# Shifted ranks in the planner, earlier weight loads and smaller SyncE jobs in a two-layer transformer kernel

## What was changed

It touches the planner's tables and the cutting of SP's jobs, no arithmetic:

- A table `LEAN` gives 19 kinds of jobs a constant bonus in ns (8 latent, 11 own). A positive one brings a job forward in rank.
- `WEIGHTS_AFTER` is 1: the weights' loads stand behind the second stack of the order.
- The job stack is cut in one job for each of the three parts (four DMAs each).
- Of spread, the write of the inverse to DRAM becomes a job of its own, in both phases and for the last latent unit.
- Estimates: SP's gather, spread and load_max, POOL's add; and step 1 of each quantization and tile_shift are marked as users of the shared port.

```diff
-WEIGHTS_AFTER = 2
+WEIGHTS_AFTER = 1
...
+LEAN = {
+    "latent": {"exp": -500, "from_piece": 15000, "high_w": 15000, "round": -4000, "scores": -500, "sums": -500, "turn_gu": 15000, "values": -8000},
+    "own": {"exp": 1000, "from_turn_k": -8000, "keep": 4000, "key": -1000, "piece": -2000, "query": 1000, "scores": 15000, "shift": 4000, "stats": 8000, "turn_h": 4000, "x_high": -4000},
+}
...
         self.once[key] = tuple(once)
+        kind = key[1] if key[1] != "from" else f"from_{key[2]}"
+        if kind in LEAN[key[0]]:
+            self.bonus[key] = LEAN[key[0]][kind]
...
-        p.job("stack", "SP", ("stack", c), 7200 if c else 3600, [("from", "query", c, DC - 1)] + ([...] if before >= 0 else []), lands=3400)
+        for m in range(len(att.pairs)):
+            p.job("stack", "SP", ("stack", c, m), 2560 if c else 1400, [("from", "query", c, DC - 1)] + ([...] if before >= 0 else []), lands=2400)
...
-                  [("round", n, k - 1) if k else ("load_weights",)] + (earlier("scale_w", n - 1) if k == 1 else []), port=k > 2)
+                  [("round", n, k - 1) if k else ("load_weights",)] + (earlier("scale_w", n - 1) if k == 1 else []), port=k > 2 or k == 1)
...
-        p.job("load_max", "SP", ("load_max", u), 1300, [("from", "turn", u)], lands=2000)
+        p.job("load_max", "SP", ("load_max", u), 1200, [("from", "turn", u)], lands=2400)
...
-                p.job("add", "POOL", ("add", pair, bank), 100 + 1.8 * att.cols(u, k2), [...] +
+                p.job("add", "POOL", ("add", pair, bank), 140 + 2.17 * att.cols(u, k2), [...] +
...
-                p.job("gather", "SP", ("gather", u), 2400, [("keep_sums", u)], lands=1800)
+                p.job("gather", "SP", ("gather", u), 2450, [("keep_sums", u)], lands=2400)
                 p.job("invert", "DVE", ("invert", u), 200, [("gather", u)])
-                p.job("gather", "SP", ("spread", u), 5000, [("invert", u)], lands=1800)
+                p.job("gather", "SP", ("write", u), 350, [("invert", u)], lands=2200)
+                p.job("gather", "SP", ("spread", u), 1750, [("write", u)], lands=2200)
...
-        p.job("load_max", "SP", ("load_max", u), 3000, [("from", "turn", u)])
+        p.job("load_max", "SP", ("load_max", u), 1200, [("from", "turn", u)], lands=2400)
...
-    job("DVE", ("tile_shift", t), 90, [("tile_rstd", t)] + earlier("center"))
+    job("DVE", ("tile_shift", t), 90, [("tile_rstd", t)] + earlier("center"), port=True)
...
-                for j, (qp, _) in enumerate(att.pairs):
-                    to = slice(32 * j, 32 * j + 32)
-                    for h in range(GH // 2 if c == 0 else GH):
-                        sp.dma_start(...).then_inc(stacked[c], 16)
+                for h in range(GH // 2 if c == 0 else GH):
+                    sp.dma_start(...).then_inc(stacked[c], 16)
...
-            elif op[0] == "spread":
+            elif op[0] == "write":
                 u = op[1]
                 sp.wait_ge(inverse_ready, u + 1)
                 sp.dma_start(inverse_dram[u]...).then_inc(inverse_out, 16)
+            elif op[0] == "spread":
+                u = op[1]
                 sp.wait_ge(inverse_out, 16 * (u + 1))
```

More of the change, by code:

```diff
@@ L406, in project @@
             p.job(f"project{c}_PE", "PE", ("query", c, m), 1720, [("from", "turn_x", c, DC - 1), ("from", "absorb", 0)], holds=True, early=True)
-            p.job(f"project{c}_ACT", "ACT", ("high_q", c, m), 600, [("query", c, m)] + earlier("stack", c - 2))
+            p.job(f"project{c}_ACT", "ACT", ("high_q", c, m), 600, [("query", c, m)] + earlier("stack", c - 2, len(att.pairs) - 1))
             p.job(f"project{c}_DVE", "DVE", ("from", "query", c, m), 710, [("high_q", c, m)], frees=("query", c, m))
@@ L429, in plan_latent @@
             p.job("stack_half", "ACT", ("stack_half", c), 3600, [("from", "query", c, DC - 1)], lands=3400)
-        p.job("stack", "SP", ("stack", c), 7200 if c else 3600, [("from", "query", c, DC - 1)] + ([("scores", *steps[last_step[before]], last_row)] if before >= 0 else []), lands=3400)
+        for m in range(len(att.pairs)):
+            p.job("stack", "SP", ("stack", c, m), 2560 if c else 1400, [("from", "query", c, DC - 1)] + ([("scores", *steps[last_step[before]], last_row)] if before >= 0 else []), lands=2400)
         if j == WEIGHTS_AFTER:
@@ L441, in plan_latent @@
         p.job("turn_w_PE", "PE", ("turn_gu", n), 440, [("scale_w", GU_PARTS - 1)], holds=True)
-        p.job("turn_w_ACT", "ACT", ("high_w", n), 600, [("turn_gu", n), ("stack", att.chunk_order[-1])])
+        p.job("turn_w_ACT", "ACT", ("high_w", n), 600, [("turn_gu", n), ("stack", att.chunk_order[-1], len(att.pairs) - 1)])
         p.job("turn_w_DVE", "DVE", ("from", "turn_gu", n), 710, [("high_w", n)], frees=("turn_gu", n))
@@ L450, in plan_latent @@
             w, masked = piece[4], piece[5]
-            p.job("piece", "PE", piece, max(120, w * 0.44), [("stack", c), ("stack_half", 0)] + [("stack_keys", k) for k in range(c + 1)], holds=True)
+            p.job("piece", "PE", piece, max(120, w * 0.44), [("stack", c, len(att.pairs) - 1), ("stack_half", 0)] + [("stack_keys", k) for k in range(c + 1)], holds=True)
             p.job("read", "DVE", ("from", *piece), 90 + 1.25 * w if masked else 75 + 1.02 * w, [piece] + ([("masks",)] if masked else []), frees=piece)
@@ L488, in plan_latent @@
             for bank in range(GH):
-                p.job("add", "POOL", ("add", pair, bank), 100 + 1.8 * att.cols(u, k2), [("exp", u, k, bank), ("exp", u, k2, bank)] +
+                p.job("add", "POOL", ("add", pair, bank), 140 + 2.17 * att.cols(u, k2), [("exp", u, k, bank), ("exp", u, k2, bank)] +
                       ([("sums", added[a - SUM_BUFFERS])] if a >= SUM_BUFFERS else []), port=True)
@@ L602, in plan_own @@
             p.job("keep", "ACT", ("keep", u), 500, [("values", pair)])
-            p.job("gather", "SP", ("gather", u), 3500, [("keep", u)])
+            p.job("gather", "SP", ("gather", u), 2450, [("keep", u)], lands=2400)
             p.job("invert", "DVE", ("invert", u), 200, [("gather", u)])
-            p.job("gather", "SP", ("spread", u), 6000, [("invert", u)])
+            p.job("gather", "SP", ("write", u), 350, [("invert", u)], lands=2200)
+            p.job("gather", "SP", ("spread", u), 1750, [("write", u)], lands=2200)
             p.job("divide", "POOL", ("divide", u), 1300, [("spread", u)], port=True)
@@ L664, in tile @@
         job("DVE", ("quant_x", t, k), (350, 100, 150, 350, 200, 200, 350, 350)[k], [("quant_x", t, k - 1) if k else ("center", t)] +
-            (earlier("scale_x") if k == 1 else []), port=k > 2)
+            (earlier("scale_x") if k == 1 else []), port=k > 2 or k == 1)
     job("POOL", ("scale_x", t), 600, [("quant_x", t, 7)] + earlier("turn_xq"), port=True)
@@ L680, in tile @@
         job("ACT" if k == 5 else "DVE", ("quant_h", t, k), (810, 100, 350, 810, 440, 650, 810, 810)[k], [("quant_h", t, k - 1) if k else ("from", "products", t, 2)] + padded +
-            (earlier("scale_h") if k == 1 else []), port=k > 2 and k != 5)
+            (earlier("scale_h") if k == 1 else []), port=k > 2 and k != 5 or k == 1)
     job("POOL", ("scale_h", t), 1400, [("quant_h", t, 7)] + earlier("turn_h", 1), port=True)
@@ L1087, in step @@
             if op[0] == "stack":
-                c = op[1]
+                _, c, j = op
+                qp, to = att.pairs[j][0], slice(32 * j, 32 * j + 32)
                 place = att.chunk_order.index(c)
```

12 lines of the change are left out of this document (7 added, 5 removed).

## What the kernel has to compute

```
x = x + attn_a(layernorm(x))    # 8 heads of 128, keys and values from a latent of 2 x 32, causal
x = x + ffn(layernorm(x))
x = x + attn_b(layernorm(x))    # 16 heads of 16, one key/value head, rope, biases, causal
x = x + ffn(layernorm(x))

def fp4_quant_dequant(x):       # blocks of 16: scale = max|x| / 6, values to 0, .5, 1, 1.5, 2, 3, 4, 6
...
def ffn(x):                     # w_gate, w_up: 704 x 256, w_down: 256 x 704
    gate = q(x) @ q(w_gate).T
    y = q(x) @ q(w_up).T
    return q(silu(gate) * y) @ q(w_down).T
```

## Baseline

| | us |
|---|---|
| median of 3 runs | 738.59 (735.37 to 740.08) |
| profiled execution | 738.56 |
| its span, slowest core (0) | 736.8 |
| spans of the 8 cores | 724.0 to 736.8 |
| PE, DVE, ACT, POOL busy | 697.6, 579.9, 387.9, 284.3 |
| mean granted TensorE clock, cores | 0.972 to 0.988 |

### Profiler output for the unedited kernel

One profiled execution on the slowest core, in us unless ns is written; L12 is line 12 of the kernel. 1 busy time (PEld: TensorE's weight loads), 2 busy tenths in 40 slices (PEclk: granted clock), 3 DMA queues, 4 the chain that ended last, 5 costly groups with the idle time before them and its releaser, 6 DMA issues.

```text
span 736.8 us, 13253 instructions; the slowest of 8 cores (724.0 to 736.8 us)
## 1 busy us (share of the span) xinstructions
PE 697.6 (95%) x4099; PEld 397.0 (54%) x4099; DVE 579.9 (79%) x1416; ACT 387.9 (53%) x779; POOL 284.3 (39%) x307
## 2 busy tenths in 40 slices
PE   8998999998999999999999999999989999999987
PEld 4455554555445444555766678787634333345654
DVE  2266688997999999899888879999858999734343
ACT  2342525632545665876676763554438507788511
POOL 4231018543766776665474563333131000001120
PEclk9898899997999999999999999999989999999998
DMA  8551044012000000000000003000000000000000
GB/s 239 126 131 23 3 101 135 2 40 63 16 1 2 2 16 2 3 15 1 9 10 1 2 3 81 5 1 0 21 10 3 17 16 1 1 1 16 10 29 7
DMA packets 22301, 21.48 MB, mean 29 GB/s; under 512 B 8634, under 2 KB 16828, under 8 KB 22204
## 3 DMA queue, kind: packets, MB, share of 16 engines
q1 hardware_dynamic: 20988, 18.28, 9.6%
q0 software_dynamic: 768, 1.57, 0.9%
q10 hardware_dynamic: 480, 0.79, 0.5%
HBM read 11.29 MB, written 0.62 MB: 16 GB/s over the span
## 4 chain that ended last, share of the span: by engine, by line
PE 57%; DVE 23%; issue 9%; ACT 6%; POOL 2%; DMA 2%; SPq 0%; POOLq 0%; ACTq 0%; DVEq 0%
PE ps_slot L1200 7%; DVE latent_piece_max L1533 7%; PE ps_scores L1246 6%; PE ps_out L1270 5%; PE ps_out L1934 4%; PE ps_slot L1997 4%; PE ps_slot L1978 3%; PE ps_scores L1914 3%; PE ps_slot L1888 3%; ACT probs L2036 2%; PE ps_sums L1293 2%; PE ps_scores L1978 2%; DVE ps_slot L1537 2%; PE ps_scores L1170 2%; PE ps_slot L1952 2%
## 5 line engine op out<-in xcount | busy, mean ns | idle before, releaser
L1387 ACT ACTIVATE probs<-ps_scores 128x512 f32<-128x512 f32 (+1 forms) x320 | 152.0, 537 | 120.6 <-PE ps_scores L1246 60.8
L1472 POOL TENSOR_TENSOR latent_both<-probs 128x512 f32<-128x512 f32 (+2 forms) x144 | 161.4, 1137 | 75.8 <-ACT probs L1387 72.2
L1533 DVE TENSOR_REDUCE latent_piece_max<-ps_slot 128x1 f32<-128x512 f32 x192 | 121.1, 680 | 14.5 <-PE ps_slot L1200 13.7
L1200 PE MATMUL ps_slot<-latent_k_stack,latent_q_stack 96*128 96x512 f32 (+3 forms) x320 | 122.5, 436 | 5.2 <-DVE latent_piece_max L1533 2.4
L1246 PE MATMUL ps_scores<-latent_q_stack,latent_k_stack 98*128 98x512 f32 (+1 forms) x320 | 109.8, 406 | 2.4 <-DMA latent_q_stack<-latent_max_part 1.8
L2036 ACT ACTIVATE probs<-ps_scores 128x512 f32<-128x512 f32 (+3 forms) x160 | 74.1, 559 | 41.2 <-PE ps_scores L1914 20.9
L1200 PEld LDWEIGHTS ps_slot<-latent_k_stack,latent_q_stack 96*128 96x128 f32 x320 | 58.7, 198 | 58.6 <-DVE latent_piece_max L1533 27.1
L1246 PEld LDWEIGHTS ps_scores<-latent_q_stack,latent_k_stack 98*128 98x128 f32 x320 | 63.0, 200 | 15.6 <-ACT probs L1387 5.0
L1270 PE MATMUL ps_out<-probs,latent_v_tiles 128*32 128x512 f32 (+3 forms) x640 | 67.7, 541 | 0.2
L1537 DVE CUSTOM_DVE_ANT_0 ps_slot<-ps_slot,future_q 128x128 f32<-128x128 f32 (+3 forms) x128 | 60.1, 511 | 8.8 <-PE ps_slot L1200 8.5
L1914 PE MATMUL ps_scores<-rotary_q_stack,rotary_k_stack 98*128 98x512 bf16 (+3 forms) x160 | 50.0, 352 | 1.3 <-ACT probs L2036 0.2
(11 more groups left out here) (293 smaller groups left out, 1285.6 us busy)
## 6 DMA issues: line engine op xcount, KB each, us to landing
latent_q_stack<-w_gate_up_T_high SPq DMA_DIRECT2D x28, 128.0 KB, 2.4
x_tok<-in_x SPq DMA_DIRECT2D x4, 512.0 KB, 10.1
latent_q_stack<-w_gate_up_T_low SPq DMA_DIRECT2D x14, 128.0 KB, 2.4
latent_inverse_all<-latent_inverse SPq DMA_DIRECT2D x28, 64.0 KB, 2.0
latent_k_stack<-latent_k_part POOLq DMA_DIRECT2D x24, 64.0 KB, 2.1
raw_gu<-in_w_gu SPq DMA_DIRECT2D x1, 1408.0 KB, 9.5
probs<-in_wqT_a SPq DMA_DIRECT2D x1, 1024.0 KB, 9.1
probs<-in_wo_a SPq DMA_DIRECT2D x1, 1024.0 KB, 10.5
```

What stands on the lines that cost most here:

```text
L1200: nc.tensor.matmul(out[:, 0:w], stacks.q[0:MROW, u % att.ring, row * P:(row + 1) * P], stacks.k[0:MROW, g % att.kv_groups, c * CH:c * CH + ...
L1387: nc.scalar.activation(probs[:, s % att.probs_slots, bank, off:], ps_s[number % SCORE_BANKS][:, off:], ACT.Exp, scale=att.scale).then_inc( ...
L1472: nc.gpsimd.tensor_tensor(both[:, a % SUM_BUFFERS, bank, off:], probs[:, 2 * pair % att.probs_slots, bank, off:], probs[:, (2 * pair + 1) ...
L1533: nc.vector.reduce_max(piece_max[:, u, row, c:c + 1], scored, AX_X).then_inc(slot_read, 1)
```

## Forecast, written ahead of the run

DVE was taken as the fuller engine from 100 to 420 us, PE from 420 to 522, with a fixed 43.3 us serial end. Terms 7 + 4 + 3 + 4 = 18 us off 738.6 gave 721 us, range 702 to 744.

## On the chip

Change in run time: -2.4%.

| | us | |
|---|---|---|
| before, median | 739.34 | 735.37 to 758.16, 4 runs |
| after, median | 719.55 | 718.26 to 722.51, 4 runs |
| ratio after to before | 0.9758 | 95% interval 0.9728 to 0.9788 |
| span, slowest core | 736.8 to 718.7 | core 0 before, core 6 after |

The kernel is 2.4% faster. The forecast was 721 with a range of 702 to 744. One run of the kernel before, the 758.16, fell in a slower state of the chip; it counts in the median above but in no ratio.

The account below looks back on a forecast made before the run.

Parts of the forecast that it names:

- The serial end: Serial chain from the last attention output at 693.5 us to the end: 43.3 us that no rank can shorten.
- Weights, -7: 60 to 100 us: earlier weights let rounding fill half of DVE's 13.2 us idle, 7 us gained.
- Shorter SP jobs, -4: Near 170 us: unit 4's maxima load, 5.1 us late, can go between cut SP jobs; 4 us gained.
- The other waits between a write and its spread have nothing of worth behind them, and cost nothing: SP's queue: waits other than that ahead of unit 4's maxima load were given no gain from cutting.
- Costs and port marks, -3: DVE's shift and hidden scale: 3 us of 10.9 spent behind POOL's port use come back.
- Ranks, -4: 522 to 640 us: own scores above feed forward products start exponentials sooner; a quarter of 16.4 us, 4 us gained.
- Rival 2: Feed forward products slip beyond 11.6 us and push out PE's full stretch; at 25 us slip, 752 us; chance 0.13.
- A first L1978 after 321 us: Sign of a wrong forecast: first feed forward products, at 309.7 us before, start after 321 us.
- no fuller before 522 us than 388.1 in 422: Sign of a wrong forecast: from 100 to 522 us DVE is busy no more than 388.1 of 422 us.
- First own scores before 515 us: Sign of a right forecast: the own phase's first scores start before 515 us.
- Rival 3: ScalarE: own exponentials among gates add 12 pairs of table loads, 31 us, half on the path; 736 us; chance 0.05.
- Rival 1: Work is conserved: early filled gaps reappear later as idle, or ranks decide little; 735 us; chance 0.22.

Follow-up runs that it names:

- weights_alone: The kernel before with only the weights' loads moved behind the second stack (WEIGHTS_AFTER = 1); ratio to before 0.9939.
- before_look_110: The kernel before with the planner's LOOK at 110 ns instead of 100, a number without meaning on the chip; 739.9 us, ratio to before 1.0024.
- no_ranks: The changed kernel with the bonus table LEAN empty; 740.5 us, ratio to before 1.0051.
- old_costs: The changed kernel with the old estimate of POOL's additions and without the new port marks; ratio to before 0.9936.
- weights_late: The changed kernel with the weights' loads behind the third stack again (WEIGHTS_AFTER = 2); ratio to before 0.9919.
- look_110: The changed kernel with the planner's LOOK at 110 ns instead of 100, a number without meaning on the chip; 725.5 us, ratio to before 0.9828.
- own_scores_only: The changed kernel with one bonus constant of the 19, own-phase scores +15000; ratio to before 1.0001.
- own_ranks_cut_sync: The kernel before with SP's jobs cut and re-estimated and the 11 own-phase constants added; ratio to before 1.0048.
- stack_whole: The changed kernel with SP's jobs uncut and their old estimates; ratio to before 0.9896.

## Review

### Why the prediction was right, and where it was not

**What bounds the kernel.** Right. The serial end stayed (42.7, then 43.9 us); the last attention output came at 674.2, where 675 was forecast. All gain was ahead of it.

**The sum** was 7 + 4 + 3 + 4 = 18 us, and the profiled spans differ by 18.1 (the medians over the cores by 15.0). The total is closer than its terms deserve:

- *Weights, -7.* 5.8 us of the 13.2 were filled, and the edit alone gives 4.5. The cover of the first load was right (scores began at 64.0, before it was 66.5). But that the filled gap brings the time is not shown. In the changed kernel DVE's idle time up to F is what it was, weights_alone gains nothing ahead of F, and before_look_110 fills the gap for nothing. Rounding starts 59 us earlier and yet its last division comes 22 us later, at 307.9 against 286.4. The ranks aren't needed for that: in no_ranks it comes at 298.0, with the first products at 330.4. In weights_alone, with the old costs, these are 269.8 and 292.2, in old_costs 276.2 and 304.3.
- *Shorter SP jobs, -4.* The delay of 5.1 us is gone, but the prediction gave a wrong reason. The load did not go between the cut jobs; the stack and the gather ahead of it were done before the maxima were ready, and that goes with the latent constants, with cut or uncut jobs (only weights_late, which has them, is still late by up to 1.5 us). Uncut, F stays in the median of the cores. The clock of 0.87 was not the rule in the kernel before either: two of its cores had 1.00 from 160 to 200 us. What also failed is "The other waits between a write and its spread have nothing of worth behind them, and cost nothing": in the own phase the cut, together with the own constants, is worth 8 to 9 us of the corrected stretch.
- *Costs and port marks, -3.* The undersized term. The shift and the hidden scale gave back 20 x (0.091 + 0.226) = 6.3 us of the 10.9, all four kinds of marked steps 6.4. That lies between the 3 us taken and the 10.9 of the bound. The rule cited there (Trainium skill, SBUF — State Buffer, "SBUF: two separate sides": one holder at a time, the other blocks) fits the trace: the steps' medians hardly moved (159 to 154 ns for the shift) while the means fell. DVE as a whole is down by 8.7, but look_110 shows that with the same marks it can be back at 580.5.
- *Ranks, -4.* The place was right, the size was not: 8.2 us of corrected stretch, of which the clock took 3.2 back (16.6 us at 1.2 GHz instead of 10.3). These are the same 8 us that the cut SP jobs need too, and not a second gain. The mechanism named, own scores above feed forward products, is not enough: in own_scores_only it moves a tile and shortens nothing.

**The rivals.** Rival 2's threshold failed. The first products slipped by 18.5 us, over its 11.6, and the kernel should have been slower by 7. It isn't. The last latent sums also came 28 us earlier (SP's gather at 406.1 instead of 434.4), and a likely reading is that the full stretch of PE starts at the end of the latent attention and not, as I had taken it, at the first product. "A first L1978 after 321 us" was thus a wrong sign to look for. So was the third one, DVE "no fuller before 522 us than 388.1 in 422": from 100 to 522 us it is busy 382.1 us, less than before, in a faster kernel, as its instructions are shorter. "First own scores before 515 us" missed too: 518.2. Rival 3's table loads did not come, 10 on that line instead of 12. The drain that the prediction cites for each switch doesn't show here: in the kernel before a load runs from 694.14 us for 1.28, and the next activation starts at 695.43. Rival 1 (work is conserved) is half right. The gap filled early did reappear as idle time: up to F DVE idles 77.4 us in both. But DVE's busy time isn't a constant of the program, 569 to 592 us for the same instructions, and the gain ahead of F matches its fall.

**What was missing.** I treated the parts as additive. They are not: one by one taken out they are worth 7.7 points, together 2.4, ranks alone -0.7, all but ranks -0.5. That the sum came out at the measured 18 us is luck: one term had the wrong reason, one is unproven, and two were too small. What was sound is the range, the end that stays, and the port as something that costs DVE.

**Still open:** why the cut SP jobs need the own constants, and which of these; how the latent constants bring the last stack forward; why DVE and POOL collide so much more in own_ranks_cut_sync ahead of F; and how much of weights_alone is the gap and how much the order.

### What to carry to other kernels

Before tuning an order, make the planner's costs true and mark shared resources: here the marked steps got 6 us shorter in all, and the constants that gain 2.9 points with the new jobs and costs gained nothing with the old ones. Judge a part of such a change by a yardstick of meaningless disturbances (here up to 0.7%), and never by its effect alone in another kernel. When a delay goes away, look in the kernels that lack the supposed cause whether it went there too. Look for work that can be pushed under a serial end whose engines idle, and cut the span at events, not at fixed times, and on every core.

### What the runs showed of the hardware

DVE's busy time isn't a measure of its work. The same 1416 instructions took between 569.0 (stack_whole) and 591.5 us (own_ranks_cut_sync), by the order alone. The largest part of the extra lies in long cases of short instructions, up to 1342 ns for a shift with a median of 159. The timeline of the kernel before shows what they are. The longest shift begins while POOL works and ends with it, at 341.45 against 341.44 us:

```profile
339.94 1.50 POOL L2220 TENSOR_TENSOR rotary_quantized<-rotary_h_work,rotary_h_scale 128x704 f32<-128x704 f32 x1 [1.82 <-DVE rotary_h_work L2364]
...
340.11 1.34 DVE L2339 SCALAR_TENSOR_TENSOR tile_shift<-tile_moments,tile_rstd 128x1 f32<-128x1 f32 x1
```

So it is for all seven of the 20 shifts that take over 0.4 us: each begins inside a POOL instruction and ends at most 0.03 us behind it. None of the 13 short ones, of some 0.15 us, begins while POOL works. A gap between mean and median of a small DVE step is the sign to look for.

The granted clock cost some runs more than an edit gave. own_scores_only spent 28.6 us of the own stretch at 1.2 GHz on its slowest core and 6.8 on another, and the stretch took 178.9 us on the one and 170.4 on the other. In before_look_110 the clock of that stretch was 1.00 on every core.
